# Attention on 8 cores: rows of negated maxima in two transfers of 32 rows instead of four of 12

**Profiler page.** One profiled execution on the slowest core, in us unless ns is written; L12 is line 12 of the kernel. 1 busy time (PEld: TensorE's weight loads), 2 busy tenths in 40 slices (PEclk: granted clock), 3 DMA queues, 4 the chain that ended last, 5 costly groups with the idle time before them and its releaser, 6 DMA issues.

```text
span 586.0 us, 9941 instructions; the slowest of 8 cores (578.1 to 586.0 us)
## 1 busy us (share of the span) xinstructions
PE 477.9 (82%) x3133; PEld 149.9 (26%) x3133; DVE 462.2 (79%) x772; ACT 352.3 (60%) x690; POOL 180.8 (31%) x319
## 2 busy tenths in 40 slices
PE   5988689889898989997888789888889854788686
PEld 2322122222222222323212212221222620112233
DVE  6687598898889889895989898999992557892476
ACT  2126478678778868774777668677778120578111
POOL 7162036315332630443054226300215230000013
PEclk8999899899999999997999889999998995699998
DMA  1324300320121023011211310320000004000000
GB/s 36 86 48 130 76 24 14 69 58 3 30 65 45 3 65 74 2 31 44 65 40 34 67 40 2 73 47 4 1 3 3 1 13 92 13 3 2 1 1 18
DMA packets 24914, 20.85 MB, mean 36 GB/s; under 512 B 7512, under 2 KB 22432, under 8 KB 24864
## 3 DMA queue, kind: packets, MB, share of 16 engines
q1 hardware_dynamic: 24864, 20.23, 14.9%
HBM read 4.43 MB, written 0.26 MB: 8 GB/s over the span
## 4 chain that ended last, share of the span: by engine, by line
PE 41%; SPq 17%; DVE 15%; issue 11%; ACT 6%; DMA 6%; POOLq 3%; POOL 1%; DVEq 0%; ACTq 0%
PE ps_pv L942 15%; SPq L636 9%; PE ps_ring L922 9%; DVE negmax L1114 8%; SPq L650 5%; ACT prob L770 5%; DMA qkx<-negT 5%; PE ps_s L926 3%; PE ps_ring L983 3%; PE ps_pv L864 2%; PE ps_ring L858 2%; POOLq L506 1%; DVE pv_turned L1152 1%; PE ps_ring L1024 1%; SPq L639 1%
## 5 line engine op out<-in xcount | busy, mean ns | idle before, releaser
L1114 DVE TENSOR_REDUCE negmax<-ps_s 128x2 f32<-128x1024 f32 x288 | 343.2, 1208 | 50.2 <-PE ps_s L926 48.0
L770 ACT ACTIVATE prob<-ps_ring 128x512 f32<-128x512 f32 x576 | 304.9, 599 | 102.4 <-PE ps_ring L922 99.9
L922 PE MATMUL ps_ring<-qkx 64*128 64x512 bf16 x576 | 180.0, 393 | 52.4 <-DMA qkx<-negT 28.3
L926 PE MATMUL ps_s<-qkx 64*128 64x512 bf16 x576 | 179.1, 402 | 15.3 <-DMA qkx<-zeros 8.1
L942 PE MATMUL ps_pv<-prob,vx 128*32 128x512 f32 (+1 forms) x1264 | 162.3, 587 | 9.9 <-ACT prob L770 4.7
L922 PEld LDWEIGHTS ps_ring<-qkx 64*128 64x128 bf16 x576 | 39.7, 94 | 222.1 <-issue 99.1
L481 POOL TENSOR_TENSOR negparts<-negmax,one 128x16 bf16<-128x16 f32 x36 | 7.8, 216 | 201.6 <-DVE negmax L1114 201.6
L864 PE MATMUL ps_pv<-zeros,identb 128*128 128x512 bf16 x168 | 45.3, 404 | 12.3 <-POOL identb L668 2.6
L1152 DVE STREAM_TRANSPOSE pv_turned<-ps_pv 128x512 f32<-128x512 f32 x36 | 25.5, 709 | 28.7 <-PE ps_pv L942 28.7
L926 PEld LDWEIGHTS ps_s<-qkx 64*128 64x128 bf16 x576 | 36.8, 94 | 26.9 <-DVE negmax L1114 13.8
L942 PEld LDWEIGHTS ps_pv<-prob,vx 128*32 128x32 f32 x1264 | 26.2, 110 | 65.8 <-issue 36.9
(11 more groups left out here) (197 smaller groups left out, 396.2 us busy)
## 6 DMA issues: line engine op xcount, KB each, us to landing
qkx<-parts SPq DMA_DIRECT2D x216, 64.0 KB, 2.0
qkx<-negT SPq DMA_DIRECT2D x144, 3.0 KB
x_before<-in_x SPq DMA_DIRECT2D x8, 256.0 KB, 3.0
w_sb<-in_w SPq DMA_DIRECT2D x2, 512.0 KB
qkx<-zeros SPq DMA_DIRECT2D x28, 32.0 KB, 1.9
out<-prob SPq DMA_DIRECT2D x2, 128.0 KB, 1.7
raw<-in_wd SPq DMA_DIRECT2D x1, 176.0 KB, 2.4
wv<-in_wv SPq DMA_DIRECT2D x2, 64.0 KB, 3.1
```

What stands on the lines that cost most here:

```text
L770: sc.activation(prob[:, b % P_RING, hh, :], ps_side[bank], ACT.Exp).then_inc(copied[bank], 1)
L922: te.matmul(ps_side[bank], kx[slot][rows, h2, P * kt:P * (kt + 1)], qx[slot][rows, h2, :], start=True, stop=True).then_inc(filled[bank], 1)
L926: last = te.matmul(out, q, k, start=True, stop=True)
L1114: ve.tensor_reduce(negmax[:, unit % 2, u + 1 - PAIR:u + 1], ps_s[pair_place(unit, u)][:], X, ALU.max, negate=True).then_inc(max_done, 1)
```

**Starting point.**

| what | value |
|---|---|
| time, median of 3 runs | 585.18 us (584.16 to 585.58) |
| the profiled execution's own time, its span | 587.76 us, 586.0 us |
| spans of the 8 cores | 578.1 to 586.0 us |
| granted TensorE clock, by core | 0.948 to 0.968 |
| PE, DVE, ACT, POOL busy | 477.9, 462.2, 352.3, 180.8 us |

**Task.**

```python
q = q * SCALE                                         # 16 heads of 8, 512 tokens per sequence
attn = jnp.einsum('bhnd,bhmd->bhnm', q, k)
attn = jax.nn.softmax(attn, axis=-1)                  # exp(s - max over the keys) / sum
out = jnp.einsum('bhnm,bhmd->bhnd', attn, v)
```

**Modification.** A part's place in `negparts` is now ordered by head pair, then by half of the partitions, with four slots where there were three; the fourth slot is zero. After the turn, the 32 rows of a head pair stand in a row in `negT` and go in one transfer to partitions 6, 22, 38, ..., 118 of `qx` (both halves at once). Before, each of four transfers took 12 rows to three partitions eight apart in one half. There are two semaphores for four, and ScalarE copies 64 rows for 48.

```diff
-        negparts_by_part = negparts[:, 0:HG * 3 * NT].rearrange("p (a h n t) -> p n a h t", a=2, h=2, n=3)
-        negT = sb("negT", [HG * 3 * NT, P], BF16)
+        negparts_by_part = negparts[:, 0:HG * 4 * NT].rearrange("p (h a n t) -> p n a h t", a=2, h=2, n=4)
+        negT = sb("negT", [HG * 4 * NT, P], BF16)
...
-        neg_rows = [sem(f"neg_rows{n}") for n in range(HG)]
+        neg_rows = [sem(f"neg_rows{h}") for h in range(2)]
...
                         wait_copied(sp, piece, unit)
-                        for a in range(2):
-                            first = ROWS * a + NEG
-                            for h in range(2):
-                                at = 3 * NT * (2 * a + h)
-                                sp.dma_start(qx[slot][first:first + 8 * 3:8, 2 * g + h, :],
-                                             negT[at:at + 3 * NT, :]).then_inc(neg_rows[2 * a + h], 16)
+                        for h in range(2):
+                            of_heads = slice(32 * h, 32 * (h + 1))
+                            sp.dma_start(qx[slot][NEG::16, 2 * g + h, :], negT[of_heads, :]).then_inc(neg_rows[h], 16)
...
-                        sc.activation(negT[:], ps[0:HG * 3 * NT, 0:P // 2].bitcast(BF16), ACT.Copy)\
+                        sc.activation(negT[:], ps[0:HG * 4 * NT, 0:P // 2].bitcast(BF16), ACT.Copy)\
...
-                        for a in range(2):
-                            pe.wait_ge(neg_rows[2 * a + hh // 2], 16 * upto("neg", unit, g))
+                        pe.wait_ge(neg_rows[hh // 2], 16 * upto("neg", unit, g))
```

More of the change, by code:

```diff
@@ L718, in _ @@
                         if upto("neg", unit, g) > 1:
-                            for h in range(HG):
+                            for h in range(2):
                                 pool.wait_ge(neg_rows[h], 16 * (upto("neg", unit, g) - 1))
```

**Effect.** New time over old: 0.9661, so faster.

The changed kernel took 564.5 us (median of 6 runs, 564.1 to 565.99) where the kernel before took 584.67 us beside it (583.03 to 585.75): ratio 0.9661, 95% interval 0.9642 to 0.9681, by the ratio 19.8 us faster. A few executions, of the kernel before too, ran 2 to 4% longer with a lower granted clock on one die; the ratios leave them out. The profiled execution's cores span 559.9 to 562.3 us with granted clocks of 0.967 to 0.973.

What follows compares the result with a forecast made beforehand. It took TensorE (82% busy, VectorE 79%) to be held by maxima transfers through SyncE's queue. 17 passages times 1.59 us gave 27 us at most; about half, 14 us, was counted, for 571 us, range 561 to 580 us.

Steps and rivals of the forecast that it cites:

- Direction and cause: A group's first turned product on TensorE, released by the first of two maxima transfers instead of the third; faster, chance 0.87.
- Issue and flight: Maxima transfers on SyncE's queue: 0.6 to 0.75 us issue each despite more source rows, flight unchanged.
- The strongest way to the other side: SyncE's issue goes by source rows: 0.75 us for 12 becomes 2.0 us for 32; slower had chance 0.06.
- 592 us: Kernel time if issue goes by rows: first pair 0.4 us later, second 0.9 us later, 36 groups.
- I count on about half, 14 us: Gain kept of 27 us at most, as VectorE, ScalarE and the q and k rows take over part of the path.
- some 27 us on the path: Upper bound from transfers of maxima on the chain that ended last: 17 passages times 1.59 us.
- the queue gets time back: SyncE's queue itself gets some 1.6 us per group back; no separate gain was given.

**Why the prediction was right, and what it undersized.**

**Direction and cause: right.** The prediction was 571 us (561 to 580), faster, because a group's first turned product waited for the third of four transfers and would now wait for the first of two. The kernel took 564.5 us, 0.9661 of before. The main cause is that landing, with 8.2 to 10.9 of the 19.8 us. With only the order of the old four transfers changed, so that the first head pair's two went first, the kernel took 575.74 us (0.9814 of before, 10.9 us), with the queue as busy as before. With the changed kernel's two transfers started 1.65 us later, behind two transfers of zeros, it took 580.34 us (0.9886); with the same zeros behind them, 570.44 us (0.9746): 1.4% apart, 8.2 us. TensorE's gap before the first turned products, summed over the 36 groups, was 33.8 us before, 8.8 us after, 31.7 us and 13.1 us in those two.

**Issue and flight: right.** It expected 0.6 to 0.75 us for the issue of a 32-row transfer and an unchanged flight. The issue took 0.613 us (median). The profile gives no landing time of the new transfers, but with the zeros ahead the product follows a transfer's start by 1.92 us, where in the old kernel the third transfer at 211.19 us released it at 213.18 us, 1.99 us. The strongest way to the other side, an issue time that goes by the rows (2.0 us for 32), did not occur. Its sum was wrong in one place: by its own rows an issue 1.25 us longer that starts 1.59 us earlier lands the first pair 0.3 us earlier, not 0.4 us later, so its 592 us rested on the second pair alone.

**"I count on about half, 14 us": near, with luck in it.** The step was that of some 27 us on the path, all from the landing, about half would come back as waits for VectorE and ScalarE; no row gave the half. Landing alone gave less than 14: with the zeros moved from ahead to behind the gap fell by 18.6 us and the time by 8.2 us, with the swapped order by 14.7 and 10.9 us. Landing and the queue's time together, from the kernel with the zeros ahead to the changed kernel, which has the same transfers and semaphores, gave 0.9886 - 0.9661 = 2.25%, 13.2 us, for 22.9 us of gap. So what comes back is between a quarter and over half, and depends on the kernel one starts from. In the whole change the gap fell by 25.0 us, VectorE's wait for scores fell from 48.0 to 32.2 us, and ScalarE's for turned products from 99.9 to 74.9 us; these waits did not grow.

**Two terms were not priced, and so the gain was undersized.** The prediction left the waits out; the old kernel with two semaphores in place of four took 580.49 us (0.9911), so 5.2 us. And it noted that the queue gets time back, but gave that no share: the changed kernel with two transfers of zeros behind the real ones, the queue's time as before, was 0.85% (5.0 us) slower than without. One path of kernels leads from before to after: merge the semaphores; take the new transfers, with the zeros ahead; move the zeros behind; drop them. Its steps give 0.9% (5.2 us, the waits), 0.25% (1.5 us, the form of the transfers, within the intervals), 1.4% (8.2 us, the landing of the first head pair) and 0.85% (5.0 us, the queue's time); together 3.39%, 19.8 us for the 14 of the prediction. Another path gives landing more (10.9 us by the swapped order), since they share waits: these are shares of a path, not terms that add in any order.

The Trainium skill, page "DMA: Bandwidth & Descriptors", section "Rules for kernel authors", says of two transfers to disjoint partition halves: don't bother, use one transfer over all 128 partitions. This case agrees in effect, though its transfers write eight partitions and not 128: 564.5 us with the halves in one transfer, while with the halves apart and in the better order it was 575.74 us; of the 11 us between them some 5 may go to the four semaphores that the latter keeps (5.2 us in the old order).

**The granted clock is a part that no run separates.** In the kernel before, on the slowest core, TensorE waited 2.8 us for the maxima of a group, until 266.55 us, and the clock fell to its lower level. That wait, on TensorE:

```profile
266.55 0.58 PE L922 MATMUL ps_ring<-qkx 64*128 64x512 bf16 x1 [2.81 <-DMA qkx<-negT]
```

Windows of that core: us, then busy time of PE, PEld, DVE, ACT, POOL (counts), then the granted clock, the DMA share and GB/s.

```profile
260.00:265.00 5.00, 3.35 (x26) 1.35 (x24) 4.84 (x12) 2.77 (x5) 0.52 (x2) 1.00 0.22 47
265.00:270.00 5.00, 3.45 (x15) 0.98 (x16) 1.50 (x2) 1.08 (x2) 4.09 (x4) 0.57 0.30 65
270.00:275.00 5.00, 4.73 (x29) 3.46 (x32) 1.82 (x3) 1.51 (x4) 0.00 (x0) 0.75 0.09 21
```

The same stretch of the changed kernel's slowest core:

```profile
250.00:255.00 5.00, 4.27 (x32) 2.21 (x32) 4.39 (x12) 3.34 (x7) 0.00 (x0) 1.00 0.30 66
255.00:260.00 5.00, 4.66 (x36) 2.62 (x36) 3.15 (x6) 1.87 (x4) 4.07 (x5) 1.00 0.36 79
```

Before, 0.57 and 0.75 are means over stretches at 2.4 and at 1.2 GHz; after, the clock stays at 2.4 GHz. The Trainium skill, page "TensorE: Matmul & The Clock Gate", Part 1, says that activity releases the throttle and idling brings it back; the trace agrees in kind, since the clock fell with the stall. But the stall alone doesn't settle it: on the core with 0.968, TensorE waited 2.44 us at the same place and stayed at 2.4 GHz. The cores of the kernel before differ in it (578.1 us at 0.968, 586.0 us at 0.948); those of the kernel after span 559.9 to 562.3 us at 0.967 to 0.973. Between two cores of like clock, 578.1 us at 0.968 before and 562.3 us at 0.967 after, each at 1.2 GHz for 37.5 us of its span, lie 15.8 us. That speaks for most of the gain being there without a change of the clock, but it is one pair of cores.

**What to carry to other kernels.**

When a consumer needs the results of several small transfers on one queue, look at which of them it needs first: the order of issue alone, with the old four transfers, was worth 10.9 us here, and one transfer with all that the first consumer needs (0.613 us of issue) beats two of about 0.70 us with a foreign one between them (564.5 against 584.67 us). Merge waits too, since the same four transfers on two semaphores in place of four gave 0.9%. And check a wait that vanishes from a view by TensorE's gap itself: in the changed kernel with two transfers of zeros ahead of the real ones, 31.7 us of gap showed as 5.0 us under the transfers' name.

**What the runs showed of the hardware that was not expected.**

- Issue time on SyncE's queue does not grow with rows in these forms: medians of 0.699 us for 12 rows to three partitions (kernel before), 0.613 us for 32 rows to eight (after), 0.562 us for 64 rows of 1 KB (before).
- Waits cost time although what they wait for is the same: with the same four transfers on two semaphores in place of four, the first turned product came 0.16 us earlier after the first transfer (median delay 3.43 for 3.59 us), and the kernel 5.2 us.
- The price of lateness is not straight: one transfer of zeros ahead of the changed kernel's two cost 2.5 us of the whole (568.87 us, within the noise of 564.5), the second a further (0.9886 - 0.9703) x 584.67 = 10.7 us (580.34 us). The rows typically landed 0.9 us early in the changed kernel (first product 2.80 us after the transfer's start, 1.92 us where it waits for it), which hides the first.
